# A two-layer block on one core: the products of attention probabilities with values of one group gathered into one slot, queries made a slot sooner, normalisation placed ahead of slot 2's score pass

**Profiler page.** One profiled execution on the slowest core, in us unless ns is written; L12 is line 12 of the kernel. 1 busy time (PEld: TensorE's weight loads), 2 busy tenths in 40 slices (PEclk: granted clock), 3 DMA queues, 4 the chain that ended last, 5 costly groups with the idle time before them and its releaser, 6 DMA issues.

```text
span 217.2 us, 4139 instructions
## 1 busy us (share of the span) xinstructions
PE 202.7 (93%) x1254; PEld 150.6 (69%) x1254; DVE 172.8 (80%) x501; ACT 132.4 (61%) x372; POOL 60.0 (28%) x153
## 2 busy tenths in 40 slices
PE   7997999859999999999999999999999999999950
PEld 3675799749865877768587776858677685867630
DVE  5898669876698879688887969888796988878585
ACT  2633410516695868777786877778587777857400
POOL 6480002710133313230531323053132205200111
PEclk9969999965599999999999999999999999999995
DMA  5759400000001045018105501810451171010003
GB/s 142 213 117 368 154 5 0 3 0 2 0 0 56 4 125 191 28 57 236 53 6 129 190 25 50 245 54 5 119 177 51 56 237 54 5 48 25 29 9 88
DMA packets 20536, 18.22 MB, mean 84 GB/s; under 512 B 6042, under 2 KB 16419, under 8 KB 20515
## 3 DMA queue, kind: packets, MB, share of 16 engines
q1 hardware_dynamic: 19986, 17.70, 27.4%
q10 hardware_dynamic: 528, 0.26, 0.4%
HBM read 17.19 MB, written 0.77 MB: 83 GB/s over the span
## 4 chain that ended last, share of the span: by engine, by line
PE 75%; DVE 10%; DMA 4%; issue 4%; ACT 2%; SPq 1%; POOL 1%; POOLq 0%; DVEq 0%; ACTq 0%
PE bank L875 59%; PE bank L1058 15%; DMA gate_sb<-L_cond_w_gate_dram 2%; DMA inv_wide<-inv_dram 1%; DVE hidden L624 1%; DMA inv_dram<-inv_rows 1%; POOL rstd L389 1%; ACT hidden L558 1%; DVE score L648 1%; DVE headsT L808 1%; DVE q_both L719 1%; POOLq L60 0%; DVE stats L691 0%; DVE x_sb L831 0%; PE bank L1000 0%
## 5 line engine op out<-in xcount | busy, mean ns | idle before, releaser
L558 ACT ACTIVATE hidden<-neg_s,neg_max 128x512 f32<-128x512 f32 (+3 forms) x128 | 70.7, 554 | 27.5 <-DVE neg_max L785 27.2
L785 DVE CUSTOM_DVE_ANT_0 neg_s<-bank,bias_sb,neg_null_now 128x512 f32<-128x512 f32 (+3 forms) x128 | 66.4, 548 | 22.4 <-PE bank L875 21.7
L1058 PE MATMUL bank<-ident,hidden 128*128 128x128 f32 x320 | 49.1, 277 | 0.2 <-ACT hidden L558 0.2
L875 PE MATMUL bank<-k_hi,q_both 128*128 128x512 f32 (+3 forms) x128 | 47.4, 375 | 1.3 <-DVE k_lo L731 1.3
L875 PE MATMUL bank<-probsT,v_sb 128*64 128x512 f32 (+3 forms) x256 | 44.6, 451 | 0.0
L875 PEld LDWEIGHTS bank<-k_hi,q_both 128*128 128x128 f32 x128 | 25.2, 197 | 22.5 <-issue 13.0
L875 PE MATMUL bank<-k_lo,q_one 65*128 65x512 f32 (+3 forms) x128 | 39.1, 335 | 0.0
L1058 PEld LDWEIGHTS bank<-ident,hidden 128*128 128x128 f32 x320 | 36.7, 142 | 3.2 <-ACT hidden L558 0.5
L263 ACT ACTIVATE probsT<-bank 128x512 f32<-128x512 f32 x40 | 23.7, 594 | 11.8 <-PE bank L1058 11.4
L265 DVE COPY probsT<-bank 128x512 f32<-128x512 f32 x40 | 27.4, 685 | 1.4 <-PE bank L1058 1.4
L875 PEld LDWEIGHTS bank<-k_lo,q_one 65*128 65x128 f32 x128 | 25.5, 199 | 1.0 <-issue 0.2
(11 more groups left out here) (153 smaller groups left out, 257.1 us busy)
## 6 DMA issues: line engine op xcount, KB each, us to landing
bias_sb<-fside_16xSxS_dram SPq DMA_DIRECT2D x8, 512.0 KB, 5.3
inv_wide<-inv_dram SPq DMA_DIRECT2D x30, 128.0 KB, 2.9
bias_sb<-fside_16xSxS_dram SPq DMA_DIRECT2D x8, 384.0 KB, 4.5
bias_sb<-fside_16xSxS_dram SPq DMA_DIRECT2D x8, 256.0 KB, 3.9
bias_sb<-fside_16xSxS_dram SPq DMA_DIRECT2D x8, 128.0 KB, 3.0
wq_sb<-L_cond_Wq_dram SPq DMA_DIRECT2D x1, 512.0 KB, 3.5
wo_sb<-L_cond_Wo_dram SPq DMA_DIRECT2D x1, 512.0 KB, 9.1
out_dram<-x_sb SPq DMA_DIRECT2D x4, 128.0 KB, 1.8
```

Source lines behind the costliest of these rows:

```text
L558: nc.scalar.activation(probs[:, b, h, at_t[t]:at_t[t] + w], neg_s[:, (b + i) % 2, off:off + w], ACT.Exp, bias=neg_max[:, b, h * QT + t:h * ...
L785: nc.vector.tensor_tensor_reduce(out=neg_s[:, (b + i) % 2, off:off + w], in0=S_BANK[(b + i) % 2][:, off:off + w], in1=bias_sb[:, par, h, a ...
L875: return nc.tensor.matmul(o, a, b, start=start, stop=stop, skip_group_check=loose)
L1058: last = nc.tensor.transpose(T_BANK[(b + i) % 2][:, cols(c)], probs[:, b, h, at:at + P], ident[:])
```

**Timings so far.**

| what | before |
|---|---|
| median of three runs | 218.51 us (216.71 to 219.71) |
| the profiled execution: its own time, its span | 218.94 us, 217.2 us |
| TensorE matmuls (PE) busy | 202.7 us (93%), 1254 instructions |
| TensorE weight loads (PEld) busy | 150.6 us (69%) |
| VectorE (DVE) busy | 172.8 us (80%) |
| ScalarE (ACT) busy | 132.4 us (61%) |
| GpSimd (POOL) busy | 60.0 us (28%) |
| mean granted TensorE clock | 0.95 of full speed |
| chain that ended last, by engine | PE 75%, DVE 10%, DMA 4%, issue 4% |

**Reference program.**

```python
xn = layernorm(x, g_in)                                   # x: (2, 512, 128)
q = (xn @ Wq).reshape(b, n, H, DH).transpose(0, 2, 1, 3) * scale   # H = 16, DH = 64
kv = xn @ Wkv
k, v = (kv[..., :DH], kv[..., DH:])                       # one key and one value head
k = jnp.concatenate([nk, k], axis=1)
v = jnp.concatenate([nv, v], axis=1)
sim = jnp.einsum('bhid,bjd->bhij', q, k) + bias           # causal and key masks follow
attn = jax.nn.softmax(sim, axis=-1)
out = jnp.einsum('bhij,bjd->bhid', attn, v)
out = out.transpose(0, 2, 1, 3).reshape(b, n, INNER) @ Wo
return layernorm(out, g_out)
x = x + _L1_cond_ref(...)
```

**Change tried.** The three pieces of the product with the values, which stood in slots 3 and 4 of the next group and slot 0 of the one behind it, are issued in one stretch in slot 1 of the group two places on (in the drain, in its slot 0 for the last group but one). The matmuls of the next queries move from slot 1 to slot 0, their high and low parts from slot 2 to slot 1. `normalise` moves from behind slot 1's score pass to the front of slot 2's, except in the drain. No instruction is added or left out.

```diff
--- before.py
+++ after.py
@@ -567,7 +567,7 @@
                             act.wait_ge(wide_ps, 1)
                             act.wait_ge(head_ok, ordinal(*two) - 1)
                             nc.scalar.activation(inv_wide[:, two[1], :], X_BANK[:], ACT.Copy).then_inc(wide_ok, 1)
-                        if i == 2 and p < PAIRS and following(p, b):
+                        if i == 1 and p < PAIRS and following(p, b):
                             queries_hi(*following(p, b), X_BANK)
                         if (p, b) == (0, 0):
                             if i == 2:
@@ -837,6 +837,8 @@
                 for b in range(B):
                     for i in range(SLOTS):
                         one, two = back(p, b, 1), back(p, b, 2)
+                        if two and i == 2 and p < PAIRS:
+                            normalise(*two)
                         if p < PAIRS:
                             score_slot(p, b, i, par, j)
                         if (p, b) == (0, 0):
@@ -849,14 +851,14 @@
                         if (p, b, i) == (0, 1, 1):
                             dve.wait_ge(ld["wo"], 16)
                             nc.vector.reduce_sum(wo_sum[:], wo_sb[:].rearrange("p (a c) -> p c a", c=C), AX.X).then_inc(wo_sum_ok, 1)
-                        if two and i == 1:
+                        if two and i == 1 and p == PAIRS:
                             normalise(*two)
                         done = lagged(p, b, i, LAG)
                         if done and (done[1] + done[2]) % 2 == 1:
                             evacuate(dve, *done)
                         if one and i == 1:
                             invert(*one)
-                        if i == 2 and p < PAIRS and following(p, b):
+                        if i == 1 and p < PAIRS and following(p, b):
                             queries_lo(*following(p, b), X_BANK)
                         if p == PAIRS and (b, i) == (0, 4):
                             last_norm(0)
@@ -1126,11 +1128,17 @@
                             transposes(*done)
                         if drain and (b, i) == (0, 3):
                             inverse_wide()
-                        if i >= 3 and one:
-                            weigh_values(*one, i - 3)
-                        if i == 0 and two:
-                            weigh_values(*two, 2)
-                        if i == 1 and p < PAIRS and following(p, b):
+                        if drain:
+
+                            if i >= 3 and one:
+                                weigh_values(*one, i - 3)
+                            if i == 0:
+                                for piece in range(len(PIECES)) if b == 0 else (2,):
+                                    weigh_values(*two, piece)
+                        elif i == 1 and two:
+                            for piece in range(len(PIECES)):
+                                weigh_values(*two, piece)
+                        if i == 0 and p < PAIRS and following(p, b):
                             q, c = following(p, b)
                             pe.wait_ge(wq_split, q)
                             if (q, c) == (1, 0):
```

**After the run.** Change in run time: -1.6%.

| what | before | after |
|---|---|---|
| median | 218.94 us (216.71 to 219.86) | 215.38 us (213.84 to 216.65) |
| ratio to before | | 0.984, 95% interval 0.981 to 0.987 |
| the profiled execution: its own time, its span | 218.94 us, 217.2 us | 216.18 us, 214.5 us |
| TensorE matmuls busy | 202.7 us | 195.5 us |
| VectorE busy | 172.8 us | 172.3 us |

Both medians are of 16 runs made together.

What follows compares the result with a forecast made beforehand. TensorE was taken to set the pace from about 60 to 200 us. Saving about 0.57 us in each of 15 groups gives 8.6 us, about three quarters expected: 218.5 - 6.5 = 212.0 us, range 208.5 to 217.0 us.

Steps and rivals of the forecast that it cites:

- fewer turns of TensorE: TensorE's value product per group: three pieces with three entries, 3.11 us, become one stretch with one entry, 2.54 us, saving 0.57 us.
- sum of 8.6 us: Saving of about 0.57 us a group on TensorE over the 15 groups that change; about three quarters of it expected.
- too little slack in the steady groups: At 8.95 us a group, VectorE's 7.9 us of work leave little slack and the work inside a group becomes uneven.
- strongest way to the other side: Slot 2's score pass held back, TensorE waits 0.7 us more than saved in 15 groups: about 229 us; slower: chance 0.08.
- delayed product of group 15: In the drain, the last group but one's value product mostly fills the wait for the inverse sums; no size given.

**Why the prediction was right in direction and too large.**

The prediction was 212.0 us with a range of 208.5 to 217.0 us; measured were 215.38 us, against 218.94 us for the kernel before. It gave a chance of 0.70 to a gain of over 2%, and 0.22 to a change within 2%; the gain was 1.6%.

**Main cause of the gain, as predicted: fewer turns of TensorE.** A turn is TensorE's change from its other matmuls to the 64-column product with the values and back. The prediction priced it from idle weight loads and a stretch already in one piece in the drain, at 0.57 us for the two turns saved in a group. The product with its entries went from 3.11 to 2.48 us, and the groups from the fourth to the fifteenth, but for two long ones, went from 9.51 to a mean of 8.87 us, 0.64 us each. With one turn put back between the pieces, the same product took 2.62 us in place of 2.31 us, 0.31 us for a turn, and groups without another wait took 9.08 us in place of 8.80 to 8.85 us. That kernel took 221.1 us, of which a part are other waits that the edit brought. The Trainium skill, TensorEngine Tiling (Array Packing), Key Properties, says that a change of tiling mode drains the engine; the trace agrees, with the weight load idle for 0.17 us ahead of the entries into the 64-column product in both kernels. That this idle time is nothing but that drain is not shown.

**The step that failed: where the gain is given back.** The prediction took a quarter off its sum of 8.6 us, 2.1 us, mainly because VectorE would have too little slack in the steady groups. There it had nearly enough: at 18.00 of 20 us busy it made the projection's load wait 0.27 us in every second group, and those groups were up to 0.11 us longer than the others. What was lost was lost in a few places, and it was more: of 15 times 0.63 us, 9.5 us, the profiled execution lost 4.7 us in groups 2 and 3, 1.7 us in two long groups, and 0.55 us ahead of group 2 and at the end. That leaves 2.5 us; its span fell by 2.7 us. So the saving was a little larger than priced and the loss more than three times as large; that 215.38 us still lies in the range is in part luck, as the range was made for another loss. The groups are the 16 passes of the attention loop, numbered from 1.

- *Group 2.* The prediction's strongest way to the other side was that the low parts of the queries and the normalisation would hold slot 2's score pass back in each of 15 groups. It happened in one, in which VectorE also reduces the output weights (1.95 us) and nothing is normalised yet. With that ahead of the moved low parts (1.41 us), slot 2's score pass came late and TensorE waited 2.84 us; its granted clock, 1.00 from 60 to 68 us, was 0.59 from 68 to 72 us. With the low parts alone put back in this one group, the wait was 1.26 us, the clock stayed at 1.00 and the kernel took 212.15 us, 3.2 us less, of which 1.58 us are the shorter wait. With the reduction taken off VectorE it took 212.28 us, while the kernel before gained nothing by the same edit (219.07 us). So this is the largest single reason why 215.38 us were measured and not 212. The 1.26 us that remained go by this reading to the pieces of the value product that moved out of this group: in the kernel before, with the same order on VectorE, a piece of 1.08 us stood there and the matmuls had no wait. No run put a piece back there.
- *Two groups of 9.81 and 9.62 us*, 1.7 us in the profiled execution. GpSimd's copy of the next queries stands behind its causal fill, which waits for the bias load. With shorter groups that copy came last. With the reduction on GpSimd, so that two groups of 9.41 and 9.04 us were left, and the fill then moved behind the copy, no group from the fourth on took more than 8.91 us; in the times of the two kernels (212.28 and 210.23 us) that 0.8 us cannot be told from noise. The prediction did not look at GpSimd's list. The Trainium skill, PSUM — Partial Sum Buffer, Engine vs sequencer instructions, calls the queue of that engine strictly first in, first out; the trace agrees, with a copy whose input was finished at 137.20 us and which started at 141.81 us, behind a fill that it does not depend on.
- *Group 16 and the drain*, 1.4 us longer. Two pieces that used to lie in groups 2 and 3 now lie behind the start of group 16: two whole products of 2.48 us stand there in place of four pieces of together 3.86 us, so that 1.1 us are moved and not lost. TensorE also waits 0.37 us for ScalarE's exponentials where no queries are left to make. The prediction let the delayed product of group 15 mostly fill the wait for the inverse sums. On TensorE there was little to fill: ahead of the projection that needs them its matmuls waited 0.30 us before the change and 0.21 us after it. All kernels with the change spent 25.9 to 26.4 us here, against 24.6 and 24.7 us without it. This was read from traces, not tested by an edit.

**A part that was under-rated: moving the queries.** The prediction counted it as work moved at no price. With the queries put back and the one stretch kept, the kernel took 224.36 us, more than before the change: VectorE was idle for 1.42 us in the stretch and late afterwards. In the changed kernel VectorE makes the early queries' low parts while TensorE is in its long stretch.

What stays open: the turns account for 0.63 of the 0.64 us a group on average, but in groups whose projection does not wait 0.66 to 0.71 us were gained, and the rest of that is not explained. The kernel before shows a load of TensorE idle for 0.39 us, put down to the score pass, behind the small piece in each of its groups from the third on; that does not explain it, since the same piece in its drain has the same 0.39 us behind it, there put down to no other engine. No run had the early queries with all three pieces in their old slots, or the normalisation in its old place, so what each is worth by itself was not measured.

**What to carry to other kernels.**

Bringing one kind of matmul together saves a measurable turn each time (0.31 us here), but a long stretch on one engine needs work on the others to fill it, so move that work along with it. Such a move has to be read at the first and last groups too, where one-off work stands in the same list: with one pass over the low parts (1.41 us) moved back behind the score pass, away from a reduction of 1.95 us, the kernel was 3.2 us faster. When the period shrinks, look at every engine's list for an item that waits for a load ahead of one that the path needs.

**What the runs showed of the hardware.**

- A turn between 128-column and 64-column matmuls cost 0.31 us on TensorE (the same product took 2.62 us in two parts and 2.31 us in one), of which 0.17 us show as an idle weight load at the entry.
- A wait of TensorE was sometimes followed by more lost time: behind the 2.84 us wait the granted clock was 0.59 from 68 to 72 us, and four matmuls took 3.09 us that took 1.88 us at a clock of 1.00. The length of the wait alone did not decide it: in one execution the clock was 0.68 around a wait of 0.93 us, in two others 1.00 around waits of 0.97 and 1.26 us.
